# Three edits to the token stage of a one-layer vision transformer on eight cores: all pixel row matmuls ahead of the patch matmuls and in other PSUM banks, the 2x2 patch level through its own weights, and low index bits stored 128 times

## The chip, the cores and the metric

The kernel runs on the 8 NeuronCores of one Trainium2 chip. Each core computes one image of the batch of eight, and no core talks to another. Inside a core the engines are PE (matmul), PEld (its weight loads), DVE (vector), ACT (scalar), POOL (GpSimd) and SP (SyncE, which only issues the loads and stores). The metric is the device time of the slowest core in microseconds (us); lower is better.

## What is computed

Per image, 3 channels of 64x64 pixels, the reference makes 256 tokens of width 192. Three levels of patches are gathered in the order of a Hilbert curve (idx0, idx1, idx2), 16 patches make a group, and each group is multiplied by its level's weights:

```python
def _level(x, idx, W, b, p, gp):          # p = 1, 2, 4; gp = 16
    t = x.reshape(Bsz, C, h, p, h, p).transpose(0, 2, 4, 3, 5, 1).reshape(Bsz, h * h, p * p * C)
    t = t[:, idx]
    t = t.reshape(Bsz, h * h // gp, gp * p * p * C)
    return t @ W.T + b                     # 256, 64 and 16 groups of 64 features
outs = [outs[0]] + [_interp_linear(o, n_tokens) for o in outs[1:]]
h = jnp.concatenate(outs, axis=-1) @ Wf.T + bf
h = h + attention(layernorm(h))            # 12 heads of 16
h = h + ffn(layernorm(h))                  # 192 -> 768 -> 192, fake-quantised
```

The change touches only the token stage, that is everything up to `h`.

## The kernel before, in words

**Loads.** SP issues six loads in this order: `cst` into the tile `early` (pixels in three layouts, indices, small constants), `low` into `low0`, `tok` (token weights and the identity), `qkv`, `ffn`, `owt`. `low` is one row of 4096 bytes in HBM, the low bytes of the indices of 32 pixel slots; line 261 reads it with `to_broadcast`, so that 128 partitions each receive the same row.

**Gathering by matmul.** For each of 42 slots (2 of the 4x4 level, 8 of the 2x2 level, 32 pixel slots) a one-hot matrix `pick_row` picks a row out of 128: DVE makes it for batches 0 to 2 and 3 to 6 by comparing (`compare`, L796), ACT for batches 7 and 8 (L643, L649), POOL for batches 9 and 10 (L295). All but the first compare need `low0` with its top bits cut off (`cut_low`, L793). `pixels(b)` (L354 to L363) multiplies the slots of batch b by three bf16 parts of the pixels, 12 matmuls for four slots, into the PSUM bank `BANK_OF[b]`. Batch 0 is the 4x4 level, batches 1 and 2 are the 2x2 level, 3 to 10 the pixels. Then `narrow(b, 2, level)` (L799 to L811, the COPY_PREDICATED of L810 on DVE) halves the columns of two batches in place, five times for pixels, one bit of the column index each time; each level waits for the one before. ACT copies what is left to SBUF (`gathered`, `pixels_gathered`), which frees the bank.

**Tokens.** PE transposes the gathered tiles: `t2` (L380), `t1` (L390) and, per half t of the tokens, `g0T` (L414). `t2` and `t1` go back to SBUF by ACT copies `t2T` and `t1T`. The 4x4 level is multiplied by its weights (`o2`, L395) and copied with its bias to `o2w` (L683). For the 2x2 level PE first multiplies W1 by its part of Wf (`w1f`, L383), ACT copies that, and later `t1T` is multiplied by `w1f` (L409) straight into the bank of `R`. `R` holds 128 rows: 64 of the 2x2 level, 48 of the pixel weights, 16 of the 4x4 level. ACT copies `R` (L691), and puts the transposed pixels under the interpolation rows of `L` (`place`, L693); `h = L' R` is L421, one product per half. DVE then takes the statistics of the first layer norm (L861 and after), while PE runs ten matmuls of no use (`keep_clock(CLOCK_NORM, 3)`, L349 called at L433), then the transposes `features` (L428) and the projections (L443 and after).

**What sets the order.** Every engine runs its own list in program order. PSUM banks are given out by `plan`, `claim`, `filled`, `take`, `free` and `read`: a `claim` on PE waits until the bank's earlier use has been freed by its reader. Ahead of the projections PE waits for `w_split`: ACT copies `whA` and `whD` (L686, L687) and POOL subtracts them from the raw weights (L315, L316).

On PE the order is pixels 0 to 2, two idle matmuls, pixels 3 to 6, `t2`, `w1f`, pixels 7, `t1`, pixels 8, `o2`, pixels 9 and 10, the sums of `R`, `g0T`. Pixels 7 to 10 use banks 0 to 3 a second time, so they also wait for pixels 1 to 4 to be copied out.

Of the kernel before, what the change touches and what calls it, by code (L numbers as in the profile page):

```python
# [15 lines left out]
F32 = mybir.dt.float32  # L16
# [7 lines left out]
ALU = mybir.AluOpType  # L24
ACT = mybir.ActivationFunctionType
# [20 lines left out]
SLOTS = TT * GP  # L46
N1, N2 = N // 4, N // 16
# [6 lines left out]
GROUPS = FIRST0 + SLOTS  # L54
BATCH = [(0, FIRST1)] + [(n, n + 4) for n in range(FIRST1, GROUPS, 4)]
BATCHES = len(BATCH)
BANK_OF = (5, 0, 1, 2, 3, 4, 5, 0, 1, 2, 3)
LEVELS = COLS.bit_length() - 1

C_X, C_ID_ROW, C_ROW, C_ONE, C_EPS = 0, 3 * XW, 3 * XW + 1, 3 * XW + 2, 3 * XW + 3  # L60
C_IDX = C_EPS + 1
C_LOW = C_IDX + (1 + LEVELS) * GROUPS
C_ALL = C_LOW + FIRST0 * P // 4
T_W2, T_W1, T_WF = 0, G2 * E, G2 * E + G1 * K1
T_L0, T_B1, T_B = T_WF + 3 * D, T_WF + 3 * D + P, T_WF + 3 * D + P + N1
T_L = T_B + 1
T_ID = T_L + N
T_ALL = T_ID + P
# [13 lines left out]
def vit_layer(nc, a, out):  # L82
    with ExitStack() as ctx:
        def sb(name, shape, dt=F32):
            return ctx.enter_context(nc.sbuf_tensor(name, shape, dt))
# [18 lines left out]
        xp = sb("xp", [P, 3, 3 * XW], BF16)  # L104
        G0, G1t, G2t = sb("G0", [P, SLOTS, CH]), sb("G1t", [P, J1, 4 * CH]), sb("G2t", [P, J2, 16 * CH])
        t1T, t2T = sb("t1T", [K1, P]), sb("t2T", [K2, P])
        w1f = sb("w1f", [K1, G1, D])
        o2w = sb("o2w", [E, P - N1])
        R = sb("R", [P, D])
        hid = sb("hid", [P, TT, D])  # L110
        hidb = sb("hidb", [P, TT, D])
# [66 lines left out]

        for b in range(BATCHES):
            plan(BANK_OF[b], "pixels", b)  # L180
        for stage in ("w1f", "o2", "R"):
            plan(6, stage)
        for stage in ("t2", "t1"):
            plan(7, stage)
        for t in range(TT):
            plan(4 + t, "g0T", t)
            plan(4 + t, "h", t)
# [67 lines left out]
        @block.sync  # L255
        def _(sp):
            def load(name, dst, src):
                sp.dma_start(dst, src).then_inc(loaded[name], 16)

            load("cst", early[:], a["cst"])  # L260
            load("low", low0, a["low"].to_broadcast([P, SLOTS * P]))
            load("tok", tok[:], a["tok"])
            load("qkv", qkv[:], a["qkv"])
            load("ffn", ffn[:], a["ffn"])
            load("owt", owt[:], a["owt"])
            for t in range(TT):
                sp.wait_ge(y_ready, t + 1)
                sp.dma_start(out[t * P:(t + 1) * P, :], yb[:, t, :]).then_inc(stored, 16)
            sp.wait_ge(stored, 16 * TT)

        @block.gpsimd
        def _(pool):
# [38 lines left out]

            pool.wait_ge(loaded["qkv"], 16)
            rawA, rawD = qkv[:, Q_A:Q_A + 3 * D], qkv[:, Q_D:Q_D + 3 * D]
            pool.wait_ge(w_hi, 2)
            gp.tensor_tensor(wlA[:], rawA, whA[:].bitcast(F32), ALU.subtract).then_inc(w_split, 1)  # L315
            gp.tensor_tensor(wlD[0:E, :], rawD[0:E, :], whD[0:E, :].bitcast(F32), ALU.subtract).then_inc(w_split, 1)  # L316


# [24 lines left out]
        def _(pe):  # L343
            mm = nc.tensor.matmul

            def keep_clock(n, bank=7):

                for _ in range(n):
                    mm(ps[:, bank, :], busy[:, 0:P], busy[:], start=True, stop=True)  # L349
# [25 lines left out]
            pe.wait_ge(compared, 3)  # L375
            pixels(5)
            pixels(6)
            pe.wait_ge(loaded["tok"], 16)
            read(pe, "pixels", 0)
            filled(nc.tensor.transpose(claim("t2")[0:K2, 0:P], G2t[:].rearrange("p j f -> p (j f)"), ident), "t2")  # L380
            o = claim("w1f")
            for g in range(G1):
                last = mm(o[0:K1, g * D:(g + 1) * D], tok[0:E, T_W1 + g * K1:T_W1 + (g + 1) * K1],  # L383
                          tok[0:E, T_WF + D:T_WF + 2 * D], start=True, stop=True)
            filled(last, "w1f")
            pe.wait_ge(picked_rows, 1)
            pixels(7)
            read(pe, "pixels", 1)
            read(pe, "pixels", 2)
            filled(nc.tensor.transpose(claim("t1")[0:K1, 0:P], G1t[:].rearrange("p j f -> p (j f)"), ident), "t1")  # L390
            pe.wait_ge(picked_rows, 2)
            pixels(8)
            o = claim("o2")
            for g in range(G2):
                last = mm(o[0:E, 0:N2], tok[0:K2, T_W2 + g * E:T_W2 + (g + 1) * E],  # L395
                          t2T[:, g * N2:(g + 1) * N2], start=(g == 0), stop=(g == G2 - 1))
            filled(last, "o2")
            pe.wait_ge(compared_by_pool, 1)
            pixels(9)
            pe.wait_ge(compared_by_pool, 2)  # L400
            pixels(10)
            oR = claim("R")
            mm(oR[:, 0:D], tok[0:E + 1, T_L0:T_L0 + P], tok[0:E + 1, T_WF:T_WF + D], start=True, stop=False)
            mm(oR[0:N1, 0:D], tok[0:E, T_B1:T_B], tok[0:E, T_WF + D:T_WF + 2 * D], start=False, stop=False)
            read(pe, "o2")
            mm(oR[N1:P, 0:D], o2w[:], tok[0:E, T_WF + 2 * D:T_WF + 3 * D], start=False, stop=True)
            read(pe, "t1")
            for g in range(G1):
                last = mm(oR[0:N1, 0:D], t1T[:, g * N1:(g + 1) * N1], w1f[:, g, :], start=False, stop=(g == G1 - 1))  # L409
            filled(last, "R")  # L410
            for t in range(TT):
                for b in range(3 + 4 * t, 7 + 4 * t):
                    read(pe, "pixels", b)
                filled(nc.tensor.transpose(claim("g0T", t)[0:F0, 0:P], G0[:, t * GP:(t + 1) * GP, :].rearrange(  # L414
                    "p n c -> p (n c)"), ident), "g0T", t)
                if t == 0:
                    keep_clock(CLOCK_TURN)
            read(pe, "R")
            for t in range(TT):
                read(pe, "g0T", t)  # L420
# [211 lines left out]
        def _(act):  # L632
# [36 lines left out]
            act.wait_ge(narrowed[1], 3)  # L669
            gathered(1, G1t[:, 0:4, :], 4 * CH)  # L670
            gathered(2, G1t[:, 4:8, :], 4 * CH)
            free(copy(t2T[:], take(act, "t2")[0:K2, 0:P]), "t2")
            free(copy(w1f[:].rearrange("k g d -> k (g d)"), take(act, "w1f")[0:K1, 0:G1 * D]), "w1f")
            act.wait_ge(narrowed[3], LEVELS)
            pixels_gathered(3)
            pixels_gathered(4)
            free(copy(t1T[:], take(act, "t1")[0:K1, 0:P]), "t1")
            act.wait_ge(narrowed[5], LEVELS)
            pixels_gathered(5)
            pixels_gathered(6)  # L680
# [4 lines left out]
            act.wait_ge(loaded["qkv"], 16)
            copy(whA[:], qkv[:, Q_A:Q_A + 3 * D]).then_inc(w_hi, 1)  # L686
            copy(whD[:], qkv[:, Q_D:Q_D + 3 * D]).then_inc(w_hi, 1)  # L687
            act.wait_ge(narrowed[7], LEVELS)
            pixels_gathered(7)
            pixels_gathered(8)  # L690
            free(copy(R[:], take(act, "R")[:, 0:D]), "R")  # L691

            def place(t):  # L693
                free(copy(L[N1:N1 + F0, t * P:(t + 1) * P], take(act, "g0T", t)[0:F0, 0:P]), "g0T", t)

            place(0)
            act.wait_ge(narrowed[9], LEVELS)
            pixels_gathered(9)
            pixels_gathered(10)
            place(1)  # L700

            def residual(norm, stage, after):

# [73 lines left out]
        def _(dve):  # L777
# [65 lines left out]
            narrow(5, 2, 4)  # L843
            narrow(7, 2, 1)
            narrow(7, 2, 2)
            narrow(7, 2, 3)
            narrow(7, 2, 4)
            for level in range(LEVELS):
                narrow(9, 2, level)

            def largest(k, n):

# [167 lines left out]
QUANT_STEPS = ((0, 0), (1, 0), (0, 2), (1, 2), (1, 1), (0, 4), (1, 4), (1, 3), (0, 5), (1, 5))  # L1020
DOWN_ORDER = [f for step, f in QUANT_STEPS if step == 1]

CLOCK_START, CLOCK_LOW, CLOCK_TURN, CLOCK_NORM, CLOCK_NORM2 = 12, 2, 4, 10, 6


def interpolation(n_in, n_out):
# [95 lines left out]
```

## Time and profile before

| | us |
|---|---|
| Time before, median of 3 runs (lowest, highest) | 63.84 (63.62, 64.21) |
| The profiled execution, device time | 64.24 |
| its slowest core (core 4), first to last instruction | 62.4 |
| its fastest core (core 6) | 60.1 |
| PE, PEld, DVE, ACT, POOL busy on core 4 | 51.5, 35.6, 41.8, 35.2, 24.4 |

A span counts from a core's first to its last instruction; the device time of this execution lies 1.8 us above the span of its slowest core. Busy shares are means over stages with different limits, so the stage that is changed has to be read by itself.

### The profile page before, as it was taken

Reading aid. Unit: us, or ns where it says so; the run is one execution under the profiler, and the core shown is the slowest. Engines: PE = TensorE matmul, PEld = TensorE weight load, DVE = VectorE, ACT = ScalarE, POOL = GpSimd, SP = SyncE. Lnnn points to the kernel's source line nnn. Section 1 sums busy time; section 2 is a strip of 40 time slices with the busy share of each in tenths; the row PEclk is TensorE's granted clock in tenths of the full one; section 3 lists DMA queues with packets and bytes.
Section 4 is the critical chain, followed back from the end, with each engine's and each line's share of the span. In section 5 each row is a group of like instructions: output and inputs, shape, how many; then the busy total and the mean of one; then the engine's idle time right before and its main releaser. Section 6 shows DMA issues by size and latency. Waiting matters only on the chain.

```text
span 62.4 us, 1247 instructions; the slowest of 8 cores (60.1 to 62.4 us)
## 1 busy us (share of the span) xinstructions
PE 51.5 (82%) x427; PEld 35.6 (57%) x429; DVE 41.8 (67%) x127; ACT 35.2 (56%) x90; POOL 24.4 (39%) x37
## 2 busy tenths in 40 slices
PE   0999903999999996995899999999999994998500
PEld 0333703979854534985788786675456833497200
DVE  3448049997690697997995977966607396559750
ACT  5222009762926296579488977856343889395010
POOL 6940008999999400000030302999900000039000
PEclk9999999999999999999999999999999999999999
DMA  0896989999940000000000000000000000000003
GB/s 0 273 218 110 171 262 313 307 334 310 333 181 6 0 0 10 0 0 10 0 0 0 0 0 0 0 0 0 10 0 0 0 0 0 0 0 0 0 11 115
DMA packets 1157, 4.64 MB, mean 74 GB/s; under 512 B 128, under 2 KB 384, under 8 KB 1024
## 3 DMA queue, kind: packets, MB, share of 16 engines
q1 hardware_dynamic: 1152, 4.58, 26.6%
q8 instruction: 3, 0.05, 0.3%
q14 instruction: 2, 0.02, 0.1%
HBM read 4.38 MB, written 0.20 MB: 73 GB/s over the span
## 4 chain that ended last, share of the span: by engine, by line
PE 59%; DMA 12%; DVE 12%; ACT 7%; issue 4%; SPq 1%; DVEq 1%
DMA low<-in_low 12%; PE ps L361 7%; PE ps L520 6%; PE ps L502 5%; PE ps L349 5%; PE ps L463 5%; PE ps L492 5%; DVE qg L1006 2%; PE ps L473 2%; ACT KK L633 2%; ACT gel L769 2%; PE ps L582 2%; DVE gel L998 2%; PE ps L395 2%; PE ps L421 2%
## 5 line engine op out<-in xcount | busy, mean ns | idle before, releaser
L349 PE MATMUL ps<-busy 128*128 128x512 bf16 x34 | 10.1, 442 | 1.6 <-DVE busy L786 1.5
L361 PE MATMUL ps<-xp,pick_row 128*128 128x96 bf16 x126 | 6.2, 206 | 2.5 <-DVE pick_row L796 2.5
L945 DVE TENSOR_REDUCE shift<-ps 128x2 fp32r<-128x512 f32 x12 | 7.7, 685 | 0.5 <-PE ps L492 0.5
L361 PEld LDWEIGHTS ps<-xp,pick_row 128*128 128x128 bf16 x126 | 5.6, 98 | 3.8 <-DVE pick_row L796 3.0
L748 ACT ACTIVATE prob<-ps 128x512 f32<-128x512 f32 x11 | 6.0, 596 | 3.0 <-PE ps L502 3.0
L810 DVE COPY_PREDICATED ps<-upper,ps 128x96 f32<-128x96 int32 (+4 forms) x24 | 6.7, 321 | 1.1 <-PE ps L361 0.8
L349 PEld LDWEIGHTS ps<-busy 128*128 128x128 bf16 x36 | 3.9, 111 | 5.8 <-issue 2.4
L321 POOL TENSOR_TENSOR V<-V,qkv 128x192 f32<-128x192 f32 x2 | 1.2, 596 | 13.5 <-ACT V L633 13.5
L339 POOL TENSOR_SCALAR gel<-gel,scal 128x256 int8<-128x256 f32 x2 | 2.1, 1050 | 10.4 <-ACT gel L769 10.4
L295 POOL TENSOR_SCALAR pick_row<-low,early 128x512 bf16<-128x512 uint8 x2 | 3.8, 1890 | 5.7 <-DVE low L793 5.7
L492 PE MATMUL ps<-KK,Q 128*128 128x256 f32 x24 | 4.2, 297 | 0.6 <-ACT KK L633 0.6
L633 ACT ACTIVATE KK<-ps 64x256 fp32r<-64x256 f32 x12 | 4.5, 372 | 0.1
L520 PE MATMUL ps<-prob,V 128*32 128x256 f32 x48 | 4.4, 390 | 0.0
L502 PE MATMUL ps<-QS,KK 128*128 128x256 f32 x24 | 4.3, 302 | 0.0
L959 DVE TENSOR_TENSOR QS<-ps,Q 128x256 fp32r<-128x256 f32 x6 | 2.5, 425 | 2.5 <-PE ps L473 2.4
L326 POOL TENSOR_SCALAR ffn<-ffn,scal 128x768 f32<-128x768 f32 (+1 forms) x3 | 3.0, 1015 | 3.0 <-DVE scal L932 3.0
L463 PE MATMUL ps<-HL,spread 96*128 96x256 f32 (+1 forms) x24 | 4.1, 298 | 0.0
L502 PEld LDWEIGHTS ps<-QS,KK 128*128 128x128 f32 x24 | 3.2, 189 | 1.2 <-DVE QS L959 1.2
L492 PEld LDWEIGHTS ps<-KK,Q 128*128 128x128 f32 x24 | 3.2, 190 | 0.9 <-ACT KK L633 0.9
L643 ACT ACTIVATE near<-low,early 128x512 bf16<-128x512 uint8 x2 | 1.3, 714 | 4.1 <-DVE low L793 4.1
L855 DVE TENSOR_REDUCE rawmax<-ffn 128x1 f32<-128x512 f32 (+1 forms) x6 | 3.6, 610 | 0.0
L463 PEld LDWEIGHTS ps<-HL,spread 96*128 96x128 f32 (+1 forms) x24 | 3.2, 189 | 0.5 <-issue 0.4
(168 smaller groups left out, 117.7 us busy)
## 6 DMA issues: line engine op xcount, KB each, us to landing
ffn<-in_ffn SPq DMA_DIRECT2D x1, 1344.0 KB, 16.0
tok<-in_tok SPq DMA_DIRECT2D x1, 928.5 KB, 10.5
qkv<-in_qkv SPq DMA_DIRECT2D x1, 674.0 KB, 12.3
low<-in_low SPq DMA_DIRECT2D x1, 512.0 KB, 7.5
early<-in_cst SPq DMA_DIRECT2D x1, 432.0 KB, 3.1
owt<-in_owt SPq DMA_DIRECT2D x1, 388.0 KB, 16.3
out<-yb SPq DMA_DIRECT2D x2, 96.0 KB, 1.7
```

Source lines behind the costliest of these rows:

```text
L295: gp.tensor_scalar(pick_row[:, first * P:end * P], low0[:, (first - FIRST0) * P:(end - FIRST0) * P], cst[:, C_ID_ROW:C_ID_ROW + 1], None, ...
L349: mm(ps[:, bank, :], busy[:, 0:P], busy[:], start=True, stop=True)
L361: last = mm(o[:, (n - first) * P:(n - first) * P + XW], pick_row[:, n * P:(n + 1) * P], xp[:, part, level * XW:(level + 1) * XW], start=(p ...
L463: last = mm(ok, spread[0:rows, k, part, i].rearrange("p h b d -> p (h b d)"), HL[0:rows, n, part, :], start=(part == 0), stop=(part == 1))
L492: last = mm(o[:, t * N:(t + 1) * N], Q1[:, s, t * P:(t + 1) * P], KK[:, s, j, :], start=True, stop=True)
L502: last = mm(o[:, t * N:(t + 1) * N], KK[:, s, j, t * P:(t + 1) * P], QS[:, s, :], start=True, stop=True)
L520: last = mm(ps[r, PV_BANK[g], 0:N], V[:, t, n, :], prob[:, n % 8, t, :], start=(t == 0), stop=(t == TT - 1))
L633: copy = lambda o, i: nc.scalar.activation(o, i, ACT.Copy)
L748: ins = nc.scalar.activation(prob[:, n % 8], i, ACT.Exp, scale=DH ** -0.5)
L810: v.copy_predicated(i[:, :, 0:w], upper[:, level, first:end].unsqueeze(2).to_broadcast([P, end - first, w]), i[:, :, w:2 * w]).then_inc(na ...
L855: v.tensor_reduce(rawmax[:, k, n:n + 1], weights[:, n * w:(n + 1) * w], axis=AX.X, op=ALU.max, apply_absolute_value=True).then_inc(absmax, 1)
L945: free(v.tensor_reduce(shift[:, s % 2, :, c], i.rearrange("p (t k) -> p t k", t=TT), axis=AX.X, op=ALU.max, negate=True), "rows", s, j)
```

## The change

1. `low` is stored in HBM as 128 equal rows and loaded without `to_broadcast`. The bytes that arrive in SBUF are the same.
2. `BANK_OF` gives batches 7 to 10 the banks 6, 7, 0, 1. PE issues pixels 7 to 10 directly behind pixels 5 and 6, ahead of `t2`, `t1` and the sums of `R`. DVE mixes the levels of `narrow(9, ...)` into those of `narrow(7, ...)`.
3. `w1f` and its copy go. The 2x2 level has a product of its own, `o1` (four PE records as with `w1f`, but 64 columns wide), an ACT copy with bias `o1w`, and one product of `o1w` into `R`. W1 is stored in chunks like W2, the bias as one column, which makes `tok` 127 words per partition shorter (1857 to 1730).
4. Order: ACT copies `t2T` and `t1T` behind the gathers of batches 5 and 6, `whA` behind those of 7 and 8, then `o1w`, gathers 9 and 10, `o2w`, `place(0)`, `place(1)`, `R`, `whD`. POOL makes `wlA` after `whA` alone. Of four idle matmuls between the `g0T` transposes two are left, behind both.

```diff
-BANK_OF = (5, 0, 1, 2, 3, 4, 5, 0, 1, 2, 3)
+BANK_OF = (5, 0, 1, 2, 3, 4, 5, 6, 7, 0, 1)
-        for stage in ("w1f", "o2", "R"):
-            plan(6, stage)
-        for stage in ("t2", "t1"):
-            plan(7, stage)
+        for bank, stage in ((2, "t2"), (3, "t1"), (2, "R"), (4, "o1"), (3, "o2")):
+            plan(bank, stage)
-            load("low", low0, a["low"].to_broadcast([P, SLOTS * P]))
+            load("low", low0, a["low"])
             pool.wait_ge(loaded["qkv"], 16)
+            pool.wait_ge(w_hi, 1)
+            gp.tensor_tensor(wlA[:], rawA, whA[:].bitcast(F32), ALU.subtract).then_inc(w_split, 1)
             pool.wait_ge(w_hi, 2)
-            gp.tensor_tensor(wlA[:], rawA, whA[:].bitcast(F32), ALU.subtract).then_inc(w_split, 1)
@@ PE
             pixels(6)
+            pe.wait_ge(picked_rows, 1)
+            pixels(7)
+            pe.wait_ge(picked_rows, 2)
+            pixels(8)
+            pe.wait_ge(compared_by_pool, 1)
+            pixels(9)
+            pe.wait_ge(compared_by_pool, 2)
+            pixels(10)
             pe.wait_ge(loaded["tok"], 16)
...
-            o = claim("w1f")
...
+            oR = claim("R")
+            mm(oR[:, 0:D], tok[0:E + 1, T_L0:T_L0 + P], tok[0:E + 1, T_WF:T_WF + D], start=True, stop=False)
+            read(pe, "t1")
+            o = claim("o1")
+            for g in range(G1):
+                last = mm(o[0:E, 0:N1], tok[0:K1, T_W1 + g * E:T_W1 + (g + 1) * E],
+                          t1T[:, g * N1:(g + 1) * N1], start=(g == 0), stop=(g == G1 - 1))
+            filled(last, "o1")
...
+            read(pe, "o1")
+            pixels_turned(0)
+            mm(oR[0:N1, 0:D], o1w[:], tok[0:E, T_WF + D:T_WF + 2 * D], start=False, stop=True)
+            read(pe, "o2")
+            filled(mm(oR[N1:P, 0:D], o2w[:], tok[0:E, T_WF + 2 * D:T_WF + 3 * D], start=False, stop=True), "R")
+            pixels_turned(1)
+            keep_clock(CLOCK_TURN, 3)
@@ ACT, the new order from the gathers of batches 5 and 6
             pixels_gathered(6)
+            free(copy(t2T[:], take(act, "t2")[0:K2, 0:P]), "t2")
+            free(copy(t1T[:], take(act, "t1")[0:K1, 0:P]), "t1")
+            act.wait_ge(narrowed[7], LEVELS)
+            pixels_gathered(7)
+            pixels_gathered(8)
+            act.wait_ge(loaded["qkv"], 16)
+            copy(whA[:], qkv[:, Q_A:Q_A + 3 * D]).then_inc(w_hi, 1)
             act.wait_ge(loaded["tok"], 16)
+            free(nc.scalar.activation(o1w[:], take(act, "o1")[0:E, 0:N1], ACT.Identity,
+                                      bias=tok[0:E, T_B1:T_B1 + 1]), "o1")
+            act.wait_ge(narrowed[9], LEVELS)
+            pixels_gathered(9)
+            pixels_gathered(10)
...
             place(1)
+            free(copy(R[:], take(act, "R")[:, 0:D]), "R")
+            copy(whD[:], qkv[:, Q_D:Q_D + 3 * D]).then_inc(w_hi, 1)
@@ DVE
             narrow(7, 2, 2)
+            narrow(9, 2, 0)
             narrow(7, 2, 3)
+            narrow(9, 2, 1)
             narrow(7, 2, 4)
-            for level in range(LEVELS):
-                narrow(9, 2, level)
+            narrow(9, 2, 2)
+            narrow(9, 2, 3)
+            narrow(9, 2, 4)
@@
-CLOCK_START, CLOCK_LOW, CLOCK_TURN, CLOCK_NORM, CLOCK_NORM2 = 12, 2, 4, 10, 6
+CLOCK_START, CLOCK_LOW, CLOCK_TURN, CLOCK_NORM, CLOCK_NORM2 = 12, 2, 2, 10, 6
@@ the inputs
-    low = low[:, FIRST0 * P:]
+    low = np.tile(low[:, FIRST0 * P:], (P, 1))
```

## Rows read from the trace of the kernel before

**Rows 1.** All cores: span in us, mean granted TensorE clock.
```profile
core 3: 60.7 us, clock 1.000
core 4: 62.4 us, clock 1.000
...
core 6: 60.1 us, clock 0.994
core 7: 61.7 us, clock 0.996
```

**Rows 2.** Chain that ended last, core 4: start us, us, what.
```profile
1.17 7.50 DMA low<-in_low
...
10.39 2.21 PE ps L361 x48
```

**Rows 3.** The same chain on core 3, 0 to 24 us.
```profile
0.74 3.91 DMA early<-in_cst
...
8.71 2.04 PE ps L361 x48
...
19.31 2.16 PE ps L349 x10
```

**Rows 4.** DMA issues of core 4, then core 3: KB, us to landing.
```profile
low<-in_low SPq DMA_DIRECT2D x1, 512.0 KB, 7.5
...
low<-in_low SPq DMA_DIRECT2D x1, 512.0 KB, 5.1
```

**Rows 5.** Stretches of core 3, then core 4; last columns: PEclk, DMA share, GB/s.
```profile
4.00:5.00 1.00, 1.00 (x4) 0.45 (x3) 0.33 (x1) 0.33 (x1) 0.00 (x0) 1.00 1.11 318
...
4.00:5.00 1.00, 1.00 (x4) 0.45 (x3) 0.85 (x3) 0.47 (x2) 0.00 (x0) 1.00 1.25 78
5.00:6.00 1.00, 0.99 (x5) 0.20 (x2) 0.98 (x2) 0.30 (x1) 0.00 (x0) 1.00 0.67 98
...
9.00:10.00 1.00, 0.00 (x0) 0.00 (x0) 1.00 (x3) 0.58 (x1) 0.41 (x1) 1.00 0.95 325
```

**Rows 6.** Timeline of core 3, DVE: start us, us, engine, line, what [idle before].
```profile
6.32 0.45 DVE L820 TENSOR_TENSOR xp<-xr,xp 128x288 bf16<-128x288 f32 x1
...
9.26 3.27 DVE L810 COPY_PREDICATED ps<-upper,ps 128x384 f32<-128x384 int32 x12
13.03 1.72 DVE L810 COPY_PREDICATED ps<-upper,ps 128x384 f32<-128x384 int32 x6 [0.49 <-PE ps L361]
15.19 1.72 DVE L810 COPY_PREDICATED ps<-upper,ps 128x384 f32<-128x384 int32 x5 [0.44 <-PE ps L361]
```

**Rows 7.** Timeline of core 3, ACT.
```profile
14.25 0.67 ACT L633 ACTIVATE whA<-qkv 128x576 fp32r<-128x576 f32 x1
...
16.78 0.33 ACT L633 ACTIVATE R<-ps 128x192 f32<-128x192 f32 x1 [1.16 <-PE ps L409]
...
17.43 0.25 ACT L633 ACTIVATE G<-ps 128x12 f32<-128x12 f32 x2
18.33 0.27 ACT L633 ACTIVATE tok<-ps 48x128 f32<-48x128 f32 x1 [0.65 <-PE ps L414]
```

**Rows 8.** Timeline of core 3, PE.
```profile
12.85 1.10 PE L395 MATMUL ps<-t2T,tok 96*64 96x16 f32 x16
...
15.62 0.32 PE L406 MATMUL ps<-tok,o2w 64*64 64x192 f32 x1
...
18.02 0.27 PE L414 MATMUL ps<-tok,G 128*48 128x128 f32 x1 [0.20 <-issue]
18.15 1.16 PE L421 MATMUL ps<-R,tok 128*128 128x192 f32 x4
```

**Rows 9.** Timeline of core 3, POOL.
```profile
7.58 3.76 POOL L295 TENSOR_SCALAR pick_row<-low,early 128x512 bf16<-128x512 uint8 x2 [3.69 <-DVE low L793]
...
17.55 1.40 POOL L316 TENSOR_TENSOR wlD<-qkv,whD 64x576 fp32r<-64x576 f32 x1
```

**Rows 10.** Chain of core 0, its twelve first idle matmuls.
```profile
1.46 5.30 PE ps L349 x12
```

More of the change, by code:

```diff
@@ L63 @@
 C_ALL = C_LOW + FIRST0 * P // 4
-T_W2, T_W1, T_WF = 0, G2 * E, G2 * E + G1 * K1
-T_L0, T_B1, T_B = T_WF + 3 * D, T_WF + 3 * D + P, T_WF + 3 * D + P + N1
+T_W2, T_W1, T_WF = 0, G2 * E, G2 * E + G1 * E
+T_L0, T_B1, T_B = T_WF + 3 * D, T_WF + 3 * D + P, T_WF + 3 * D + P + 1
 T_L = T_B + 1
@@ L106, in vit_layer @@
         t1T, t2T = sb("t1T", [K1, P]), sb("t2T", [K2, P])
-        w1f = sb("w1f", [K1, G1, D])
-        o2w = sb("o2w", [E, P - N1])
+        o1w, o2w = sb("o1w", [E, N1]), sb("o2w", [E, P - N1])
         R = sb("R", [P, D])
@@ L380, in _ @@
             filled(nc.tensor.transpose(claim("t2")[0:K2, 0:P], G2t[:].rearrange("p j f -> p (j f)"), ident), "t2")
-            o = claim("w1f")
[L382 to L387, printed above, removed]
             read(pe, "pixels", 1)
@@ L390, in _ @@
             filled(nc.tensor.transpose(claim("t1")[0:K1, 0:P], G1t[:].rearrange("p j f -> p (j f)"), ident), "t1")
-            pe.wait_ge(picked_rows, 2)
-            pixels(8)
+            oR = claim("R")
[6 more added lines that the diff above has]
+            filled(last, "o1")
             o = claim("o2")
@@ L397, in _, with pixels_turned @@
             filled(last, "o2")
[L398 to L411, printed above, removed]
+            def pixels_turned(t):
                 for b in range(3 + 4 * t, 7 + 4 * t):
@@ L415, in _ @@
                     "p n c -> p (n c)"), ident), "g0T", t)
-                if t == 0:
-                    keep_clock(CLOCK_TURN)
+            read(pe, "o1")
[5 more added lines that the diff above has]
+            keep_clock(CLOCK_TURN, 3)
             read(pe, "R")
@@ L671, in _ @@
             gathered(2, G1t[:, 4:8, :], 4 * CH)
-            free(copy(t2T[:], take(act, "t2")[0:K2, 0:P]), "t2")
-            free(copy(w1f[:].rearrange("k g d -> k (g d)"), take(act, "w1f")[0:K1, 0:G1 * D]), "w1f")
             act.wait_ge(narrowed[3], LEVELS)
@@ L676, in _ @@
             pixels_gathered(4)
-            free(copy(t1T[:], take(act, "t1")[0:K1, 0:P]), "t1")
             act.wait_ge(narrowed[5], LEVELS)
@@ L684, in _ @@
                                       bias=tok[0:E, T_B:T_B + 1]), "o2")
[L685 to L691, printed above, removed]
             def place(t):
@@ L696, in _ @@
             place(0)
-            act.wait_ge(narrowed[9], LEVELS)
-            pixels_gathered(9)
-            pixels_gathered(10)
             place(1)
+            free(copy(R[:], take(act, "R")[:, 0:D]), "R")
+            copy(whD[:], qkv[:, Q_D:Q_D + 3 * D]).then_inc(w_hi, 1)
             def residual(norm, stage, after):
@@ L1082 @@
     tok[0:K1, T_W2:T_W1] = chunks(L0_tok_W2, K2)
-    tok[0:E, T_W1:T_WF] = arr(L0_tok_W1)
+    tok[0:K1, T_W1:T_WF] = chunks(L0_tok_W1, K1)
     tok[0:E, T_WF:T_L0] = arr(L0_tok_Wf).T.reshape(3, E, D).transpose(1, 0, 2).reshape(E, 3 * D)
@@ L1088 @@
     tok[0:E, T_L0 + N1:T_L0 + N1 + F0] = arr(L0_tok_W0)
-    tok[0:E, T_B1:T_B], tok[0:E, T_B] = arr(L0_tok_b1)[:, None], arr(L0_tok_b2)
+    tok[0:E, T_B1], tok[0:E, T_B] = arr(L0_tok_b1), arr(L0_tok_b2)
     tok[0:N1, T_L:T_ID], tok[P - N2:P, T_L:T_ID] = interpolation(N1, N), interpolation(N2, N)
```

## The prediction

> **What bounds the kernel now.** I read first the spans of all cores, since the metric is the slowest one. They fall into two groups: four cores at 61.7 to 62.4 us and four at 60.1 to 60.7 [rows 1]. The clock does not tell the groups apart: the slowest core has 1.000, the fastest 0.994.
>
> Next the chain that ended last, on one core of each group. On core 4 it starts with the load of `low`, in flight from 1.17 to 8.67 us, and PE starts pixels 3 to 6 only at 10.39 [rows 2]. On core 3 it starts with the load of `early`, landed at 4.65, and PE starts the same matmuls at 8.71 [rows 3]. The difference, 1.68 us, is the difference of the spans (62.4 - 60.7 = 1.7). So a slow core is a core on which `low` came late. The issues say the same: 512 KB take 7.5 us to landing on core 4 and 5.1 on core 3 [rows 4].
>
> Then the stretches. From 4 to 6 us core 4 receives 78 and 98 GB/s with its DMA engines busy (share 1.25 and 0.67), while core 3 receives 318 GB/s at share 1.11. Later, with other loads, core 4 receives 325 GB/s [rows 5]. Its engines hold packets of `low` and move few bytes.
>
> Last the order of work on core 3, which shows what is left once `low` is in time. DVE is busy up to 6.77 us with the third part of the pixels (L820) [rows 6], and `low` is there at 1.17 + 5.1 = 6.27 [rows 3, 4]: it is hidden. From 9.26 DVE narrows; it idles 0.49 and 0.44 us for the pixel matmuls of batches 7, 8 and 9, 10, and ends at 16.91 [rows 6]. Then come the second `g0T` transpose at 18.02 and `h` from 18.15 to 19.31 [rows 8]. The ten idle matmuls start right there, at 19.31 [rows 3], and the first norm is behind `h` on DVE.
>
> **Part 1, `low` as 128 rows.** Nothing is added on chip: one issue, 128 destination rows of 4096 bytes, the same 512 KB. Removed is the reading of one 4 KB row 128 times. The trace has no such load of `low`, so two bounds. Below: nothing changes, and core 4 keeps its 7.5 us. Above: it comes at the rate of other loads, 512 KB at 318 to 325 GB/s [rows 5], 1.6 us behind `early`. On core 3 that is 4.65 + 1.6 = 6.25, what `low` has there already (6.27). I take this end, since every other load of the slow cores runs at the normal rate and only the shared row does not. Past 6.27 nothing is gained, as DVE works to 6.77. So slow cores become like core 3: 1.7 us off the slowest span.
>
> That 78 to 98 GB/s stand against 318 for the same bytes [rows 5] is like what the Trainium skill reports in "DMA: Bandwidth & Descriptors", section "Latency and other measured facts": reads whose rows lie at large powers of two apart fell from 207 to 103 GB/s, with channel aliasing named as an unverified cause, and contiguous tiles are the remedy. The trace agrees in size; which address is at fault no row shows. [...]
>
> **Part 2, pixels first.** Times are those of core 3. PE ends pixels 3 to 6 at 10.75, 48 matmuls in 2.04 us [rows 3]. Pixels 7 to 10 are 48 more: 12.79. Their inputs: the picks of POOL end at 7.58 + 3.76 = 11.34 [rows 9], ahead of pixels 10 at about 12.3; banks 6 and 7 are unused, banks 0 and 1 only need the patches of batches 1 and 2 copied out. No new wait.
>
> DVE ends the first twelve `narrow` at 12.53. Eleven are left, six and five. In two blocks as before they are 2 x 1.72 us and end at 15.97; at the mixed rate of the first twelve (3.27 / 12 = 0.27 each) 3.0 us and 15.53 [rows 6], somewhat less since they hold fewer wide steps. The new order is mixed, so I take 15.4: DVE is done 1.5 us sooner (16.91 before), at least 0.94.
>
> **Part 3, the way to `h`.** DVE no longer binds; ACT and PE in turn do. The last level of batches 7 and 8 stands three small steps before DVE's end, at about 14.7. Then on ACT [rows 7]: two gathers 0.25 (14.95), `whA` 0.67, overlapping its neighbours by about 0.1 (15.5), `o1w` at the 0.27 of a small copy (15.7), gathers 9 and 10 (15.9), `o2w` 0.27 (16.1), `place(0)` 0.27 (16.3). `qkv` is there: before, `whA` ran at 14.25. On PE [rows 8]: `t2`, `t1`, the first product of `R` and `o1` (four records against four of `w1f`, 64 columns in place of 192) cost about 1 us behind 12.79 with a wait for `t1T`, so `o1` is ready near 14.3; `o2` 1.10 more, 15.4, before `o2w` wants it. The removed `w1f` products, their copy and two of the four wide products into `R` (some 0.3 each) lay on PE's way before; now PE waits for ACT anyway and their removal is hidden. Behind `o2w` at 16.1: its product 0.32, of which the last 0.1 overlaps, the transpose 0.27 (16.6), `place(1)` 0.27 (16.9), the copy of `R` 0.33 behind it, 17.2 with the overlap. `h` starts at 17.2 in place of 18.15, and now both halves find their inputs: four records at 0.24 spacing and the last at 0.33 give 18.25, against 19.31. Before, the second half waited for `place(1)`, which began at 18.33 [rows 7]. Gain 1.05 us; bounds 0 (ACT's new queue eats it all) and DVE's 1.5.
>
> **Part 4, what is moved.** `whD` goes behind `R` on ACT, 17.1 to 17.75; the deviations queued behind it need `h` at 18.25 and more, so nothing waits. POOL's `wlD` (1.40 us [rows 9]) then ends near 19.2 instead of 18.95. The projections on PE wait for it, but come behind the 2.16 us of idle matmuls [rows 3], past 20.4: hidden with 1.2 us of slack; if that cover were gone, the price is the overhang of `wlD`. Idle matmuls between the transposes, 4 to 2, lie under the copy of `R`. `tok` is 63.5 KB shorter, 0.2 us at 318 GB/s, for loads nobody waits for.
>
> **Sum.** Slowest span: 62.4 - 1.7 (`low`) - 1.05 (order) = 59.65. The device time of that execution, 64.24, becomes 61.5. The median before is 0.4 below that execution; I place the median after between 61.1 and 61.5, at 61.3.
>
> **Rivals.**
>
> A. As summed, 61.3. Own range 60.7 to 62.0: the reorder gives up to 1.5 (0.45 less) and the cores differ a little, or it gives only 0.4.
>
> B. `low` stays late. For it: on four cores the broadcast is nearly at full rate (5.1 us to landing [rows 4]), so the row alone is not enough to stall a core; two cores together may be at fault whatever they read. Against it: the same cores run the later loads side by side at 325 GB/s [rows 5]. Then the order is still worth what it is worth behind a late `low`: 64.24 - 1.05 - 0.4 = 62.8.
>
> C. `low` is cured and the order gives nothing: every step moved behind ACT makes a new wait (`whA` ahead of `o1w`, `o1w` ahead of the first transpose, `R` last). For it: ACT's list from 14.7 to 17.2 has no slack. Against it: its terms sum to 17.2, a microsecond short of 18.15. Time 64.24 - 1.7 - 0.4 = 62.1.
>
> D. Slower: TensorE's clock falls. PE now has its 48 pixel matmuls in one block and then, from 12.8 to 17.2, about 2.5 us of work with waits and two idle matmuls fewer. If the granted clock went to 0.5 there and stayed through `h`, the ten idle matmuls and the four transposes, that stretch doubles. Row for the price: twelve 128x512 matmuls take 5.30 us on core 0 at its start, 0.43 from start to start, the 1.2 GHz level, against ten in 2.16 later, 0.22, the 2.4 GHz level [rows 10, 3]. `h` 1.16, the idle ones 2.16 and the transposes, as much as two of L414 [rows 8], 0.5, make 3.8 more: 61.3 + 3.8 = 65.1. It turns the sign from 2.5 us lost on. Against it: core 4 has PE empty from 8 to 10 us and the granted clock stays 1.00 [rows 5].
>
> The Trainium skill, "TensorE: Matmul & The Clock Gate", section "HAM oscillation — how this bites in real kernels", says that a PE kept waiting between bursts falls back to half clock; that speaks against this change. The empty stretch of core 4 [rows 5] shows no such fall.
>
> **Chances.** A 0.67, B 0.12, C 0.15, D 0.04, the rest 0.02. The time is that of A. The range takes A, B and C from 60.6 to 62.9 and leaves D and tails out. This kernel's measurement tells about 1% from no change, that is 0.64 us: faster means under 63.2, slower over 64.5. A and C are faster; of B's 62.8 a third would fall within 1%. With D and the rest: faster 0.89, same 0.06, slower 0.05.
>
> **What would show it.** Part 1: `low` to landing about 5 us on every core, no stretch below 200 GB/s from 4 to 6 us, all chains beginning with `early`, spans within about 1 us. Part 2: no idle time of DVE for L361 in its `narrow`, 23 of them without a break, the last ending 1.5 us nearer to the landing of `early`. Part 3: `h` starts about 12.5 us after `early` lands on core 3 (13.5 before), released by the copy of `R`. Part 4: projections not released by `wlD`. Wrong would be: `low` still at 7 us (B), ACT waiting for `o1` or for `qkv` (C), or PEclk below 9 between slices 8 and 16 (D).

## The result and the profile after

The changed kernel takes 64.58 us (median of 6, 64.31 to 64.68) against 63.88 for the kernel before (6 runs, 63.62 to 64.21), a ratio of 1.0087 with a 95% interval of 1.0055 to 1.0119: slower by 0.9%, where 61.3 us was forecast. The profiled execution took 64.59 us. Some executions of every kernel here are slower than its others by some per cent; medians below are over all executions, while ratios, and the counts of cores given beside them, leave those out.

All cores of that execution, span and mean granted TensorE clock:

```profile
core 0: 60.0 us, clock 0.999
core 1: 62.8 us, clock 0.928
core 2: 61.6 us, clock 0.972
core 3: 62.2 us, clock 0.973
core 4: 61.3 us, clock 0.972
core 5: 61.5 us, clock 0.967
core 6: 61.4 us, clock 0.972
core 7: 60.3 us, clock 0.995
```

Before, the slow group had full clock [rows 1]. Now the two cores that kept their clock, 0 and 7, are the fastest, 60.0 and 60.3 us; the fastest core in the profile of before took 60.1 [rows 1]. The six others have 0.973 or less. The page of core 1 shows where, in its strip of the granted clock (40 slices of 1.57 us, tenths of full speed):

```profile
PEclk9999999999655569999999999999999999999975
```

Stretches of core 1, columns as in [rows 5]:

```profile
13.00:14.00 1.00, 0.47 (x4) 0.25 (x2) 0.97 (x4) 0.54 (x6) 0.94 (x2) 1.00 1.02 317
...
15.00:16.00 1.00, 0.88 (x16) 0.78 (x14) 0.68 (x4) 0.89 (x4) 0.93 (x6) 1.00 0.96 307
16.00:17.00 1.00, 0.74 (x5) 0.41 (x5) 0.00 (x0) 0.68 (x5) 1.00 (x5) 0.58 0.55 212
17.00:18.00 1.00, 1.00 (x6) 0.29 (x3) 0.00 (x0) 0.15 (x1) 1.00 (x1) 0.50 0.26 102
```

PE is busy 0.47 of the first of these microseconds, works with waits until 16, and then the clock goes to 0.50, the 1.2 GHz level, until about 23 us. The waits on core 1, from its timeline:

```profile
14.02 0.59 PE L391 MATMUL ps<-tok 65*128 65x192 f32 x2 [0.44 <-ACT t2T L632]
...
16.26 0.38 PE L407 MATMUL ps<-tok,G 128*48 128x128 f32 x1 [0.39 <-ACT o1w L685]
```

Five of the six cores that fell, and the two that did not, have the same two waits within 0.01 us; the sixth, core 4, has 0.40 and 0.39. Cores 0, 2, 3, 4, 6 and 7 have one more, of 0.28 us, ahead of `h`. What the low clock costs is read from the chains of core 0, then core 1, from `h` on:

```profile
17.59 0.92 PE ps L420 x4
18.51 2.16 PE ps L347 x10
...
18.67 1.51 PE ps L420 x4
20.18 3.61 PE ps L347 x10
```

The idle matmuls end at 20.67 on core 0 and at 23.79 on core 1. Of these 3.1 us, 0.35 is a later start (ACT gathers batches 7 and 8 at 15.11 us on core 1, at 14.76 on core 0); the rest, 2.8 us, is the slower clock: 0.73 ahead of `h`, 0.59 in `h`, 1.45 in the idle matmuls. The spans differ by as much (62.8 against 60.0). The ten idle matmuls, there to hold the clock under the layer norm, do harm at the low clock: on core 1 the normalised rows are ready at 22.44 us, and the transposes queue behind idle matmuls until 23.79.

The parts that were to win. The load of `low`, issues of core 4, then core 3:

```profile
low<-in_low SPq DMA_DIRECT2D x1, 512.0 KB, 5.6
...
low<-in_low SPq DMA_DIRECT2D x1, 512.0 KB, 6.5
```

The slow group's 7.5 us of [rows 4] is gone, but so are the fast group's 5.1: all eight cores take 5.6 to 6.5. The wide spread became a narrow one, and a dip is left. Core 3 receives 256 GB/s from 4 to 5 us and 110 from 5 to 6, before recovering.

```profile
4.00:5.00 1.00, 1.00 (x5) 0.41 (x4) 0.33 (x1) 0.35 (x1) 0.00 (x0) 1.00 0.98 256
5.00:6.00 1.00, 0.79 (x4) 0.17 (x2) 0.87 (x2) 0.48 (x2) 0.00 (x0) 1.00 0.80 110
```

Timeline of DVE on core 0, which answers to [rows 6]:

```profile
9.34 6.06 DVE L810 COPY_PREDICATED ps<-upper,ps 128x384 f32<-128x384 int32 x23
```

Twenty-three `narrow` steps stand in one group, as on all eight cores, ending at 15.40 here, in place of 16.91 in three groups with two waits. Behind it ACT, on core 0:

```profile
14.76 0.25 ACT L632 ACTIVATE G<-ps 128x12 f32<-128x12 f32 x2 [0.98 <-DVE ps L810]
14.90 0.68 ACT L632 ACTIVATE whA<-qkv 128x576 fp32r<-128x576 f32 x1
15.47 0.30 ACT L685 ACTIVATE o1w<-ps,tok 64x64 f32<-64x64 f32 x1
...
16.22 0.27 ACT L632 ACTIVATE tok<-ps 48x128 f32<-48x128 f32 x1 [0.16 <-PE ps L407]
16.92 0.27 ACT L632 ACTIVATE tok<-ps 48x128 f32<-48x128 f32 x1 [0.43 <-PE ps L407]
17.21 0.33 ACT L632 ACTIVATE R<-ps 128x192 f32<-128x192 f32 x1
```

`R` is copied at 17.21 to 17.54 and `h` starts at 17.59, where the forecast had 17.2 and the kernel before 18.15 [rows 8].

### The profile page after: what moved, and what is told of

The parts are those of the page before. It is cut to its first block, busy times and chain, and to the rows that moved or that the text cites. A ratio compares the mean times of both kernels' runs of the same rounds, so it can differ in the third digit from the quotient of the medians.

```text
span 62.8 us, 1238 instructions; the slowest of 8 cores (60.0 to 62.8 us)
## 1 busy us (share of the span) xinstructions
PE 53.1 (85%) x423; PEld 36.1 (58%) x423; DVE 41.3 (66%) x127; ACT 34.8 (55%) x90; POOL 24.4 (39%) x37
## 4 chain that ended last, share of the span: by engine, by line
PE 50%; DVE 21%; DMA 9%; ACT 8%; issue 5%; SPq 1%; DVEq 1%
DMA low<-in_low 9%; DVE ps L810 8%; PE ps L347 7%; PE ps L519 6%; PE ps L501 5%; PE ps L462 5%; PE ps L491 5%; DVE qg L1009 2%; PE ps L420 2%; PE ps L472 2%; DVE pick_row L796 2%; ACT KK L632 2%; ACT gel L769 2%; PE ps L581 2%; DVE gel L1001 2%
## 5 line engine op out<-in xcount | busy, mean ns | idle before, releaser
L347 PE MATMUL ps<-busy 128*128 128x512 bf16 x34 | 12.5, 524 | 1.5 <-DVE busy L786 1.5
L810 DVE COPY_PREDICATED ps<-upper,ps 128x96 f32<-128x96 int32 (+4 forms) x24 | 6.2, 320 | 0.1
L359 PE MATMUL ps<-xp,pick_row 128*128 128x96 bf16 x126 | 5.7, 206 | 0.6 <-DVE xp L820 0.6
L864 DVE BATCH_NORM_STATS2 stats<-ps 128x6 f32<-128x192 f32 x4 | 1.4, 366 | 5.1 <-PE ps L420 4.1
```

The source lines that it names most:

```text
L810: v.copy_predicated(i[:, :, 0:w], upper[:, level, first:end].unsqueeze(2).to_broadcast([P, end - first, w]), i[:, :, w:2 * w]).then_inc(na ...
```

## The experiments

The two theories put against each other from the start were the gaps theory (the changed order leaves PE waiting between 13 and 17.6 us, and that is why its clock falls) and the block theory (the clock falls because 126 pixel matmuls now stand close together). Times and ratios are against the kernel before on the same chip. Span lists are in the order of the cores 0 to 7.

### Each half alone

`e1_low_only` is the kernel before with

```diff
-            load("low", low0, a["low"].to_broadcast([P, SLOTS * P]))
+            load("low", low0, a["low"])
-    low = low[:, FIRST0 * P:]
+    low = np.tile(low[:, FIRST0 * P:], (P, 1))
```

> The kernel before with only the 128 rows of low; every order as before. Gaps theory (the changed order leaves PE waiting between 13 and 17.6 us and the granted clock falls there, which costs some 2.5 us) and block theory (the clock falls because all pixel matmuls now stand in one block) both expect the clock at 0.99 or more on all cores, low landed after about 5.9 us everywhere, and the slowest span 1.2 to 1.7 us shorter: 62.2 to 62.7 us. If the new load of low itself were to blame for the loss, this run would be at 64 us or above.

Measured: 63.10 us against 64.16, ratio 0.9863 (0.978 to 0.9945), spans 60.8, 60.7, 60.9, 61.0, 61.3, 61.2, 60.8, 60.9. `low` lands after 5.5 us at best and 6.2 at worst, core 6, then core 4:

```profile
low<-in_low SPq DMA_DIRECT2D x1, 512.0 KB, 5.5
...
low<-in_low SPq DMA_DIRECT2D x1, 512.0 KB, 6.2
```

The time lies 0.4 us above what was expected of this run. The stored rows win 1 us, not the 1.7 of the forecast: the slowest core gains about a microsecond (62.4 to 61.3), and the fastest gives up some tenths (60.1 to 60.7). No core lost its clock.

`e2_order_only` is the changed kernel with those lines turned back.

> The changed kernel with the broadcast load of low back. Gaps and block theory alike: the clock falls on most cores (mean 0.93 to 0.97) and low is late on four of them, so both losses stand: 65.5 to 66.3 us. If the new load were to blame: about 63 us with clock 0.99.

Measured: 64.91 us, ratio 1.0144 (1.004 to 1.0248), somewhat below the range expected and far above the 63 us that would have blamed the load. Core 0 and core 4 of the spans:

```profile
core 0: 63.0 us, clock 0.955
...
core 4: 63.1 us, clock 0.927
```

Seven of eight cores lose clock in the stage. One kept it and took 59.6 us, with `low` early (6.42 us): so fast is the new order when nothing disturbs it. The loss is in the order, not in the load.

### Filling PE's waits

`e3_filled` is the changed kernel with

```diff
+            read(pe, "pixels", 5)
+            keep_clock(2, 4)
             oR = claim("R")
...
             filled(last, "o2")
+            read(pe, "pixels", 6)
+            keep_clock(2, 5)
             read(pe, "o1")
...
-CLOCK_START, CLOCK_LOW, CLOCK_TURN, CLOCK_NORM, CLOCK_NORM2 = 12, 2, 2, 10, 6
+CLOCK_START, CLOCK_LOW, CLOCK_TURN, CLOCK_NORM, CLOCK_NORM2 = 12, 2, 3, 10, 6
```

> The changed kernel with idle matmuls in the three waits of PE: two behind the t1 transpose, two behind o2, three in place of two ahead of h (7 in all, 0.22 us each). Gaps theory: granted clock 0.99 or more on all cores, spans of 60.0 to 60.7 us, 61.6 to 62.2 us of device time. Block theory: the dense block is untouched and PE does more work, so the clock falls as in the changed kernel, 64.5 us or more.

`e12_filled_again` is the same kernel in a later group of runs.

> The same kernel as e3_filled, run again beside the other two. Gaps theory: 62.5 to 63.0 us, granted clock 0.98 or more on all cores; block theory: as the changed kernel, above 64 us.

Measured: 62.82 us, ratio 0.9802 (0.9731 to 0.9873), and again 62.67, ratio 0.9783 (0.973 to 0.9836). That is 0.6 us above what the gaps theory expected at first and 1.7 us below the least that the block theory allowed. On all sixteen cores of the two profiles the granted clock stays full through the stage. The timeline of PE on core 1 of `e12_filled_again`:

```profile
13.77 0.61 PE L347 MATMUL ps<-busy 128*128 128x512 bf16 x2 [0.21 <-ACT G L636]
...
14.64 0.45 PE L397 MATMUL ps<-t1T,tok 96*64 96x64 f32 x4
14.92 1.06 PE L402 MATMUL ps<-t2T,tok 96*64 96x16 f32 x16
15.91 0.60 PE L347 MATMUL ps<-busy 128*128 128x512 bf16 x2
...
17.15 0.81 PE L347 MATMUL ps<-busy 128*128 128x512 bf16 x3
18.03 0.92 PE L424 MATMUL ps<-R,tok 128*128 128x192 f32 x4
```

PE does more work, the pixel block is untouched, and the time falls by 1.8 to 1.9 us. That takes the block theory out: what PE does behind the block is the cause. `h` again takes 0.92 us. The idle matmuls are wide and also stand next to narrow products, such as the sixteen of `o2` with 16 columns, so this run alone does not part the waits from those products; `e9_before_no_turn` below makes a wait alone.

`e4_fill_last` changes the last constant alone, five idle matmuls ahead of `h` in place of two.

> The changed kernel with five idle matmuls in place of two ahead of h, the waits further ahead left open. Gaps theory: this is too late for the cores whose clock falls at 16.2 to 16.6 us and enough for some that fall at 17.5 to 18.3; three more matmuls cost up to 0.4 us of their own where R is there first. Spans 60.5 to 62.8, clock below 0.98 on some cores, 63.5 to 64.6 us. Block theory: unchanged, 64.6 to 65 us.

Measured: 64.40 us, ratio 0.9983 (0.9937 to 1.003); three of eight cores lose clock in its profile. `e5_fill_mid` has the two idle matmuls between `o2` and the transpose alone.

> The changed kernel with two idle matmuls between o2 and the first g0T transpose, the other waits as they are. Gaps theory in its simple form (the sum of waits between 13 and 17.6 us counts, wherever filled): 0.43 us of some 1.1 us are filled, as much as e4_fill_last filled further on, where 2 of 8 cores still fell; so 1 to 3 cores fall, spans to 62, 63.6 to 64.4 us. If the waits right behind the pixel block are what counts, all of the six cores still fall: 64.4 us or more.

Measured: 63.53 us, ratio 0.988 (0.9835 to 0.9924); in its profile four cores lose clock, cores 1 to 4, with means of 0.963 to 0.972.

One profile each says little about which place helps more, as the cores that fall change from run to run. Counted over more executions, cores with a mean clock of 0.973 or less are 39 of 48 in the changed kernel, 19 of 40 in `e4_fill_last`, 12 of 48 in `e5_fill_mid`, none of 72 in the two groups of the filled kernel and none of 312 in the kernel before. So 0.43 us of filling in the middle saves more cores than 0.65 us more ahead of `h`, and it takes more off the time (ratio 0.988 against 0.998). Each place helps in part and neither is enough, and since the slowest core counts, the time follows in full only when all are saved, as with seven matmuls in three places. Whether fewer would do in this order was not tried; five do in `e10_wha_in_gap` below, where the middle wait is closed in another way.

### The same fall made in the kernel before

`e9_before_no_turn` is `e1_low_only` without its four idle matmuls between the `g0T` transposes:

```diff
-CLOCK_START, CLOCK_LOW, CLOCK_TURN, CLOCK_NORM, CLOCK_NORM2 = 12, 2, 4, 10, 6
+CLOCK_START, CLOCK_LOW, CLOCK_TURN, CLOCK_NORM, CLOCK_NORM2 = 12, 2, 0, 10, 6
```

> The kernel before with the 128 rows of low (as e1_low_only) and without its four idle matmuls between the g0T transposes. That leaves one wait of about 1 us at 17 to 18 us in an otherwise full PE. Gaps theory: if 1 us is enough the clock falls on some cores and the time is 64 us or more; if only several waits together with the narrow matmuls of o2 do it, the clock stays at 0.99 and the time at 63.1. Block theory: no change from e1_low_only, 63.1 us.

Measured: 64.04 us, ratio 0.9993 (0.9941 to 1.0044), as the gaps theory expected if one wait is enough, and not the 63.1 of the block theory: the whole gain of `e1_low_only` is lost. In the profile one core falls, core 2, its strip and its PE timeline:

```profile
PEclk9999999999995599999999999999999999999999
```

```profile
18.30 0.27 PE L414 MATMUL ps<-tok,G 128*48 128x128 f32 x1 [1.01 <-ACT G L633]
18.42 1.59 PE L421 MATMUL ps<-R,tok 128*128 128x192 f32 x4
20.24 2.05 PE L349 MATMUL ps<-busy 128*128 128x512 bf16 x5 [0.22 <-issue]
```

After one wait of 1.01 us, in a PE that is otherwise full, this core goes to the low clock: `h` takes 1.59 us where it took 1.16 [rows 8]. The seven other cores have the same wait, 0.96 or 0.97 us, and keep their clock, so such a wait makes a fall possible, not certain. Cores with a mean clock of 0.973 or less are 15 of 64, against none of 32 in `e1_low_only`. The four matmuls of no use were worth 0.8 to 0.9 us. That the order of before needed no others because its patch products stood between the pixel batches is a likely reading that no run tests alone.

### What holds up h, and what the weights for the projections cost

`e8_wha_late` is the changed kernel with two idle matmuls behind `t1`, none in the middle, three ahead of `h`, and

```diff
-            act.wait_ge(loaded["qkv"], 16)
-            copy(whA[:], qkv[:, Q_A:Q_A + 3 * D]).then_inc(w_hi, 1)
...
             free(copy(R[:], take(act, "R")[:, 0:D]), "R")
+            act.wait_ge(loaded["qkv"], 16)
+            copy(whA[:], qkv[:, Q_A:Q_A + 3 * D]).then_inc(w_hi, 1)
             copy(whD[:], qkv[:, Q_D:Q_D + 3 * D]).then_inc(w_hi, 1)
```

> The changed kernel with two idle matmuls behind t1 and three ahead of h, and whA moved on ACT behind R, next to whD. If ACT's list between the gathers of batches 7, 8 and h is what binds h, as the chain says (whA 0.6 us of it), h starts 0.3 us sooner than in e3_filled, and with POOL's two subtractions ending near 21 us just ahead of the projections the slowest span is 60.4 to 60.9: 62.3 to 62.7 us. If the late subtractions bind instead, projections start later than in e3_filled: 62.8 us or more. Clock above 0.98 on all cores if the gaps theory holds, since o2 and the first transpose now follow without a wait.

Measured: 64.73 us (median of 4, 63.54 to 65.14), too few comparable executions for a ratio; six cores between 61.3 and 61.7. This is the rival of the expectation, 62.8 us or more. `h` does start sooner, 0.2 us. The time is lost behind it. DVE and POOL of core 5:

```profile
20.27 1.30 DVE L884 SCALAR_TENSOR_TENSOR newton<-root,minus_half 128x1 f32<-128x1 f32 x2
```

```profile
18.68 1.41 POOL L312 TENSOR_TENSOR wlA<-qkv,whA 128x576 fp32r<-128x576 f32 x1 [1.90 <-ACT whA L634]
20.04 1.39 POOL L314 TENSOR_TENSOR wlD<-qkv,whD 64x576 fp32r<-64x576 f32 x1
```

Two steps on one element per partition take 1.30 us and end at 21.57, just behind POOL's subtraction, which ends at 21.43. All eight cores show the same, 1.30 or 1.31 us with an end 0.14 or 0.15 us behind POOL's. In the changed kernel on core 0 the same two take 0.35 us, after POOL has ended at 19.59; there it is the step before them that is caught (`minus_half`, 0.45 in place of 0.17 before, ending at 19.62 just behind POOL):

```profile
19.17 0.45 DVE L870 TENSOR_SCALAR minus_half<-mv 128x2 f32<-128x2 f32 x1
...
19.79 0.35 DVE L882 SCALAR_TENSOR_TENSOR newton<-root,minus_half 128x1 f32<-128x1 f32 x2
```

So the price of late weights is not the wait of the projections but a DVE that stands still. The Trainium skill, "SBUF — State Buffer", section "Who interferes with whom", has VectorE and GpSimd take turns on a shared pair of ports, a VectorE instruction with two SBUF inputs against a GpSimd one that reads SBUF for its whole length. The trace agrees: the two steps `newton` read `root` and `minus_half` from SBUF and take 1.30 us against 0.35. `minus_half` reads one tile only and is held up too. With DVE late, PE is empty for 1.14 us ahead of the transposes, and two cores lose their clock in this place, at 23.4 and 24.6 us; through the stage that was filled all eight keep it. The fastest execution, 63.54 us, in which no core has a mean clock under 0.98, is still 0.9 us behind the filled kernel.

`e10_wha_in_gap` keeps those idle matmuls and puts `whA` right behind the copy `t1T`, into ACT's wait of 0.98 us.

> The changed kernel with two idle matmuls behind t1 and three ahead of h, and whA on ACT right behind t1T, in the 0.98 us that ACT waits for the narrowing of batches 7 and 8. Theory that ACT's list binds h: without whA on it h starts 0.2 us sooner than in e12_filled_again (PE's chain of o2, transposes and products then binds), POOL is free earlier, and the clock holds as in e8_wha_late: slowest span 60.9 or less, 62.3 to 62.7 us. Rival, that qkv is not there by 13.8 us on the slow cores, or that PE waits anyway: 62.8 us or more.

Measured: 62.89 us, ratio 0.9805 (0.9743 to 0.9868), no better than the filled kernel and just in the range of the rival. Five idle matmuls hold the clock on all eight cores in all five executions. ACT of core 0:

```profile
13.82 0.69 ACT L634 ACTIVATE whA<-qkv 128x576 fp32r<-128x576 f32 x1
...
17.31 0.33 ACT L634 ACTIVATE R<-ps 128x192 f32<-128x192 f32 x1
```

From the end of the narrowing to the first statistics DVE waits 2.76 us, as in `e8_wha_late`, against 2.93 in `e12_filled_again`. These 0.17 us are less than what the slowest core's `low` varies by, so the time does not show them. On ACT it is now the transposes and products of PE that are waited for.

### What is left in the load of low

`e7_tok_behind_low` is `e3_filled` with the first of these lines ahead of the load of `tok`, `e11_tok_behind_early` is `e10_wha_in_gap` with the second:

```diff
+            sp.wait_ge(loaded["low"], 16)
...
+            sp.wait_ge(loaded["cst"], 16)
             load("tok", tok[:], a["tok"])
```

> e3_filled, and SP issues tok (and all loads behind it) only when low has landed. Theory that the 128 rows of low are now slowed by sharing the DMA engines with tok: low lands within 5.0 to 5.3 us of its issue in place of 5.4 to 6.5, DVE never waits for it, slowest span 60.3 or less, 62.0 to 62.4 us. Rival, that low is bound by what lies ahead of it (early) and by HBM itself: landing unchanged near 5.9, and the later tok makes t2 wait: 62.8 to 63.5 us.

> e10_wha_in_gap, and SP issues tok and what follows only when early has landed, so that low has the DMA engines alone. Theory that low is slowed by sharing with tok: low lands 5.3 to 5.7 us from its issue against 5.4 to 6.5, which e7_tok_behind_low showed, but now tok and qkv come some 2 us earlier than there. If qkv lands by 13.8 us: 62.0 to 62.4 us; if whA has to wait for qkv as in e7_tok_behind_low: 63 us or more.

Measured for the first: 64.68 us, ratio 1.008 (1.003 to 1.013), worse than both of the ranges expected. In its profiled execution, 63.73 us, `low` lands after 4.6 to 5.8 us in place of 5.4 to 6.5, but on three cores the chain of the stage starts with another load (core 3):

```profile
7.02 9.67 DMA qkv<-in_qkv
```

`whA` waits for it until 16.71 us and `o1w`, the transposes and `R` stand behind `whA` on ACT. The queue behind a delayed load is delayed with it. That is not the whole loss: the five other executions that the ratio uses take 64.2 to 64.7 us, and in each of them one or two cores have a mean clock of 0.973 or less, while none does in the profiled one. That the wait for `qkv` opens waits on PE that the idle matmuls no longer cover is likely, but no trace shows such an execution. Measured for the second: 62.54 us, ratio 0.9763 (0.9712 to 0.9814), the lowest median here, though the intervals of the filled kernels overlap with it; `low` lands after 4.6 to 6.5 us, not the 5.3 to 5.7 expected. Two cores, 5 and 2, have it after 4.8 and 4.6 us and take 59.3 and 59.7 us, core 6 has it at 6.5 and takes 60.8:

```profile
core 5: 59.3 us, clock 1.000
core 6: 60.8 us, clock 0.995
```

Sharing the DMA engines with `tok` is at most a part of the delay. What else stalls a core between 5 and 6 us is open.

`e13_filled_broadcast` is `e3_filled` with the broadcast load back.

> e3_filled with the broadcast load of low back: the changed order with the clock held and low late on half the cores. If the 128 rows are worth the same here as on the kernel before (0.8 to 1.0 us), 63.4 to 63.8 us with spans in two groups; if the order had made the landing of low indifferent, 62.7.

Measured: 64.47 us (median of 4; its profiled execution 63.94), against 64.47 for the kernel before in this group, too few comparable executions for a ratio. The spans stand in two groups again, at full clock in the stage:

```profile
core 1: 60.0 us, clock 0.987
core 2: 62.1 us, clock 0.987
core 3: 60.2 us, clock 0.991
```

`low` takes 7.6 us on core 2 and 5.2 on core 1. Against the 62.42 and 62.94 of the two profiled executions with stored rows, which come from other groups of runs, the rows are worth 1.0 to 1.5 us here, somewhat more than expected. So the order does not make the landing of `low` indifferent.

## Why the prediction was wrong

The step that failed is the argument that set rival D aside: that PE's waits behind the pixel block would leave the clock as it was. The sum has no term for the clock. It cost 1.8 to 1.9 us and turned the sign. Two terms that the sum has were too large as well, `low` and the way to `h`. With the clock held by idle matmuls the kernel takes 62.67 to 62.82 us, above the 61.3 forecast but inside the range.

**What bounds the kernel.** The reading was right: two groups of cores, told apart by the landing of `low`. `e1_low_only` closes the gap between them.

**Part 1, the load.** The direction was right, the size was not. The term was 1.7 us; `e1_low_only` measured 1.06 (64.16 - 63.10). The step that failed is that `low` comes at the rate of other loads and is hidden at 6.27 us: in the changed kernel it landed after 5.6 to 6.5 us in place of 5.1, and DVE, ready at 6.8, waits on the slowest core (1.17 + 6.5 = 7.7). That the shared row was the cause is borne out for the 7 us cases; the remaining dip to 110 GB/s with 128 stored rows shows that it was not the only one. Rival B had a true part: with the shared row the late core is one of each pair of neighbours, which the last section counts. But stored rows end that, so it is not "whatever they read".

**Part 2, pixels first.** Right for DVE: all 23 `narrow` steps run through on every core and end at 15.40 on core 0, as forecast. PE takes the block without a wait; the new waits come behind it.

**Part 3, the way to `h`.** The order of the steps was right, their sum 0.4 us short: 17.59 in place of 17.2. The removed `w1f` products were hidden, as said. The second transpose ends at 16.89 on core 0 in place of 16.6, because the product of `o1w`, counted as hidden, comes only after the first transpose and is 0.3 us on the chain. The rest, 0.1 us, is in the copy of `R`, which follows `place(1)` with hardly any overlap, and in the step from it to `h`. The gain at the end of `h` on an undisturbed core is 19.31 - 18.51 = 0.8 us, not 1.05.

**Part 4, what is moved.** The projections did not wait for `wlD`, as said. But "hidden with 1.2 us of slack" looked only at PE. POOL's subtraction now overlaps the norm on DVE and costs 0.17 us there (from the start of the `mv` step to that of `newton` it is 0.96 us on core 0, and 0.79 on core 3 of before); `e8_wha_late` shows what it costs when it falls on the wrong step.

**Rival D.** This is what happened, and it was given 0.04. Its place (12.8 to 17.2 us), its trigger (waits, fewer idle matmuls) and its form (`h` and the idle matmuls at the low clock) are what the profile shows. Its price of 3.8 us doubled all of `h`, the idle matmuls and the transposes; core 1 shows 2.8, the transposes at full clock again. The step that failed is the argument against it: core 4 of before kept 1.00 [rows 5] across this wait, so shorter waits were taken to be harmless.

```profile
10.39 2.21 PE L361 MATMUL ps<-xp,pick_row 128*128 128x96 bf16 x48 [2.47 <-DVE pick_row L796]
```

That row could not bear it, nor could the three other late cores of before, which kept full clock across waits of 0.9 to 1.1 us in the same place. Each is one wait with 30 pixel matmuls and two idle ones ahead of it and 48 more behind it, and says little of eight cores with several waits and narrow products between them, where the slowest core decides. Why a long wait there is harmless and short ones here are not is not shown. The Trainium skill's rule in "TensorE: Matmul & The Clock Gate", section "HAM oscillation — how this bites in real kernels", that a PE kept waiting between bursts falls back to half clock, speaks in the same direction as the trace: with two or three waits of 0.28 to 0.44 us six of eight cores fell, and in `e9_before_no_turn` one core did after a single wait of 1.01 us. Not every wait does it, as core 4 of before shows.

**The sum again.** Forecast 61.3; with the clock held 62.67 to 62.82, with slowest spans of 60.6 and 61.1 in the profiles against the 59.65 of the sum. Of this, 0.35 us is what even the undisturbed core 0 of the changed kernel misses (60.0): the way to `h` and DVE beside POOL. The other 0.6 to 1.1 us is `low`, late on the slowest core, and the idle matmuls themselves, which end some 0.1 us behind the point where PE could go on. What is left, 0.4 us in one group and 0.1 in the other, is in the step from the span to the median. The clock is 1.8 to 1.9 us more (64.58 less the filled kernel; the groups ran at different times, and the ratios say the same: 1.0087 less 0.978 or 0.980, times 63.9, is 1.8 to 1.9).

## What to carry to other kernels

A reordering that makes an engine wait less can make TensorE wait more, and TensorE's waits have a price of their own: before moving its work together, count the waits that open behind the block and fill those with matmuls of no use in a free bank, on all cores, since one that falls sets the time. Idle matmuls found in a tuned kernel belong to the order that they stand in, so when the order changes their places have to be chosen anew. A transfer that all cores of a chip make at once is to be read on all of them, best and worst, because a cure of the worst can take something from the best.

## What the runs showed of the hardware

The granted clock fell on six of eight cores with no wait of PE longer than 0.45 us between 13 and 17.6 us, and on one core of eight after a single wait of 1.01 us, while waits of 0.9 to 2.5 us on four cores passed without a fall before the change. Two cores of the changed kernel kept their clock with the same waits as those that fell. Which cores fall changes from run to run, so the fall is not tied to the core; nor do the lengths of the waits alone decide it.

Two VectorE steps that each read small operands in SBUF took 1.30 us in place of 0.35 on all eight cores of `e8_wha_late`, where GpSimd was in the middle of a subtraction of 576 columns when they started.

Reading one 4 KB row 128 times on eight cores landed, in three profiles, after 5.0 to 6.2 us on one core of each pair (0 and 1, 2 and 3, 4 and 5, 6 and 7) and after 6.5 to 7.6 us on the other. Which of the two is late changes from execution to execution, but it is one of each pair: in 39 executions of the kernel before, the spans of the two cores of a pair differ by 0.6 us or more in 154 of 156 pairs. In `e1_low_only`, with 128 stored rows, they differ by 0.7 at most. What the two cores of a pair contend for is not shown. 128 stored rows, loaded in the order of before, land after 4.9 to 6.9 us in nine profiles. Why they are slower than the shared row at its best was not found.
